# Linear attention in one ladder of eight chunks, a reordered routed stage, normalisation on ScalarE, and earlier expert loads

**Trace summary.** One profiled execution on the slowest core, in us unless ns is written; L12 is line 12 of the kernel. 1 busy time (PEld: TensorE's weight loads), 2 busy tenths in 40 slices (PEclk: granted clock), 3 DMA queues, 4 the chain that ended last, 5 costly groups with the idle time before them and its releaser, 6 DMA issues. The chain is left out here.

```text
span 790.3 us, 13082 instructions
## 1 busy us (share of the span) xinstructions
PE 630.8 (80%) x4746; PEld 421.2 (53%) x4746; DVE 519.6 (66%) x1368; ACT 324.9 (41%) x635; POOL 243.6 (31%) x217
## 2 busy tenths in 40 slices
PE   4797465774888788999889899898888776998786
PEld 3575354652677544232248788787332121986453
DVE  1244979754283577878874888747856888654575
ACT  1231110352555464455423546431333269743064
POOL 6716611414030020100116586624200156700330
PEclk9897777787899856999999999979788999899889
DMA  6852440102000010000010000001200010000002
GB/s 204 284 172 62 121 119 24 71 2 49 8 1 1 1 35 38 0 1 0 1 37 7 8 13 14 8 7 43 91 1 1 1 37 0 1 4 1 1 1 54
DMA packets 18944, 30.06 MB, mean 38 GB/s; under 512 B 6466, under 2 KB 15810, under 8 KB 18242
## 3 DMA queue, kind: packets, MB, share of 16 engines
q1 hardware_dynamic: 16322, 19.80, 8.8%
q0 software_dynamic: 2560, 9.44, 3.8%
HBM read 27.25 MB, written 1.05 MB: 36 GB/s over the span
## 5 line engine op out<-in xcount | busy, mean ns | idle before, releaser
L166 POOL TENSOR_TENSOR norm_rstd<-norm_var,minus_half 128x16 f32<-128x16 f32 x16 | 47.0, 2936 | 302.8 <-DVE norm_var L160 302.8
L1311 ACT ACTIVATE m_g<-PS,w_slot 128x512 f32<-128x512 f32 x96 | 60.8, 685 | 71.8 <-PE PS L1364 71.6
L1253 DVE TENSOR_TENSOR m_gw<-m_g,PS 128x512 f32<-128x512 f32 x96 | 61.0, 676 | 17.4 <-ACT m_g L1311 8.4
L1364 PE MATMUL PS<-m_xT,w_slot 64*128 64x512 f32 x192 | 64.1, 649 | 4.1 <-ACT m_g L1311 4.0
L1388 PE MATMUL PS<-m_gw,w_slot 128*64 128x512 f32 x192 | 57.0, 663 | 1.2 <-DVE m_gw L1253 1.2
L106 PE MATMUL PS<-w_base 128*128 128x128 f32 x342 | 49.8, 298 | 2.9 <-PEq L2770 1.6
L106 PEld LDWEIGHTS PS<-w_base 128*128 128x128 f32 x342 | 42.8, 154 | 10.3 <-issue 7.9
L1372 PE MATMUL PS<-m_gT,m_sel 48*128 48x512 bf16 x96 | 23.5, 404 | 18.8 <-DVE m_gw L1253 14.4
L2156 ACT COPY rat_xf<-PS 64x512 f32<-64x512 f32 x32 | 33.4, 1043 | 5.4 <-PE PS L2209 5.0
L148 DVE BATCH_NORM_STATS2 norm_halves<-H 128x6 f32<-128x64 f32 x256 | 33.8, 209 | 2.1 <-PEq L2770 2.1
L244 POOL DMA_INDIRECT tok_windows<-in_emb,tok_ids x32 | 30.5, 954 | 11.3 <-issue 9.5
(11 more groups left out here) (339 smaller groups left out, 1609.0 us busy)
## 6 DMA issues: line engine op xcount, KB each, us to landing
rff_routed<-in_routed SPq DMA_DIRECT2D x64, 129.0 KB, 2.1
w_slot<-in_w_rat SPq DMA_DIRECT2D x1, 1525.0 KB, 11.9
w_slot<-in_w_win SPq DMA_DIRECT2D x1, 1378.5 KB, 5.8
w_slot<-in_w_m SPq DMA_DIRECT2D x1, 1329.0 KB, 5.7
w_slot<-in_w_early SPq DMA_DIRECT2D x1, 1092.0 KB, 9.1
rat_inv<-in_rat_taps SPq DMA_DIRECT2D x1, 1024.0 KB, 7.5
rat_hf<-in_rat_taps SPq DMA_DIRECT2D x1, 1024.0 KB, 8.0
out<-H SPq DMA_DIRECT2D x8, 128.0 KB, 2.2
```

Of the source, the lines that this page charges most:

```text
L166: nc.gpsimd.tensor_tensor(N.rstd[:], N.var[:], C.minus_half[:], ALU.pow).then_inc(S["norm_rstd"], 1)
L1253: nc.vector.tensor_tensor(gw[:, i % 2, half, :], g[:, i % 2, half, :], gate_bank[half], ALU.mult)\
L1311: nc.scalar.activation(g[:, i % 2, half, :], hid_bank[(n - 1) % 3], ACT.Gelu, bias=b1[:, s:s + 1])\
L1364: nc.tensor.matmul(hid_bank[n % 3], w1[lane(half), s, :], pair_of(xT, pair)[lane(half)], start=True, stop=True).then_inc(S["hid_ps"], 1)
```

**Starting point.**

| what | value |
|---|---|
| median of 3 runs | 790.41 us (786.49 to 791.85) |
| the profiled execution | 792.43 us, its span 790.3 us |
| linear attention, first and last of VectorE's work | 68.0 to 144.2 us |
| routed stage: VectorE's two weight additions | 4.54 us from 145.37 |
| routed stage, last addition to `H` ends | 191.4 us |
| rational convolution, first statistics to VectorE's first work after its eight steps | 636.85 to 675.74 us |

**Task.**

```python
def linear_attention(x, Wq, Wkv, Wproj, bproj):      # 8 heads of 8
    q, k = elu(x @ Wq.T) + 1, elu(x @ Wk.T) + 1      # split into heads
    inv = 1 / maximum(einsum('bhnd,bhd->bhn', q, k.sum(axis=2)), 1e-6)
    context = einsum('bhnd,bhne->bhde', k, v)
    attn = einsum('bhnd,bhde->bhne', q, context) * inv[..., None]
    return merge_heads(attn) @ Wproj.T + bproj

def routed_ffn(x, route, ...):                       # route: one expert per 64 tokens
    h = relu(x @ Wi.T + bi)
    for l in range(2):
        h = relu(h @ Ws[l].T + bs[l] + h @ Wr[l, route].T + br[l, route] + h)
    return h @ Wo.T + bo

def rational_convolution(x, h0, num, den):           # L = 256
    Hr = irfft(rfft(num, L) / rfft(den, L))
    return irfft(einsum('bli,ijl->blj', rfft(x, 2 * L), h0 + rfft(Hr, 2 * L)))[:, :L]

h = h + linear_attention(layernorm(h), ...)
h = h + routed_ffn(layernorm(h), ...)
...
h = h + rational_convolution(layernorm(h), ...)
```

**Modification.** The linear attention becomes a ladder: each engine takes the steps of all eight chunks at a fixed spacing of 28, with no break after four. The denominators are kept once per head (16 columns in place of 128), the attended values are formed with tokens on the partitions and turned by a transpose before the projection, and the output is biased in place in PSUM. ScalarE scales the normalised chunks 4 to 7 and copies the turned values. GpSimd adds the shared weights for all eight chunks in this stage. SyncE reads 48 route numbers in the token stage, and starts the loads of four chunks there after the gather of the fourth chunk; before, it started two after the sixth. In the routed stage the second layer's biases come before the next normalisation. In the rational convolution VectorE centres the four chunks at once, ScalarE scales them, and a copy of ScalarE takes two chunks of one half of the frequencies in place of one chunk of both. The core of the diff:

```diff
+def norm_scale(nc, v, S, N, xc, xn, it):
+
     for w in range(W):
         v.wait_ge(S["norm_centred"], it * W + w + 1)
         v.wait_ge(S["norm_rstd"], it + 1)
         nc.vector.tensor_tensor(xn[:, w], xc[:, w], bcast(N.rstd[:, w * G4:(w + 1) * G4], 2, D), ALU.mult)\
             .then_inc(S["normed"], 1)
...
-            sp.wait_ge(gathered[5], 16 * G4)
-            C.experts.load(sp, (0, 1))
+            C.experts.read_routes(sp, 6 * SEGS)
+            sp.wait_ge(gathered[3], 16 * G4)
+            C.experts.load(sp, (0, 1, 2, 3))
...
-        v1 = sb("v1", [P, W, U, 2, P])
-        cm = sb("cm", [P, W, 2, P])
-        num = sb("num", [P, W, U * P])
-        inv = sb("inv", [P, W, U * P])
+        v1 = sb("v1", [P, W, U, WIDE])
+        cm = sb("cm", [P, W, WIDE])
...
-            C.experts.load(sp, (2, 3, 4, 5, 6, 7))
+            C.experts.load(sp, (4, 5, 6, 7))
...
-            nc.gpsimd.memset(v1[:, :, :, 1, :], 1.0).then_inc(S["ones"], 1)
+            nc.gpsimd.memset(v1[:, :, :, P:WIDE], 1.0).then_inc(S["ones"], 1)
...
-            for c in range(CHUNKS // 2):
+            for c in range(CHUNKS - 1):
                 C.experts.add_shared(pool, nc.gpsimd.tensor_tensor, c)
                 C.experts.add_bias(nc, C, c)
-            norm_rstd(nc, pool, S, C, N, 1)
-            for c in range(CHUNKS // 2, CHUNKS // 2 + 1):
-                C.experts.add_shared(pool, nc.gpsimd.tensor_tensor, c)
-                C.experts.add_bias(nc, C, c)
+                if c == 0:
+                    norm_rstd(nc, pool, S, C, N, 1)
             prepare_next_rstd(nc, pool, C)
+            C.experts.add_shared(pool, nc.gpsimd.tensor_tensor, CHUNKS - 1)
+            C.experts.add_bias(nc, C, CHUNKS - 1)
...
+            def mask_context(c):
+                w = c % W
+                v.wait_ge(S["ctx_ps"], c + 1)
+                nc.vector.tensor_tensor(cm[:, w], PS[w][:, 1, 0:WIDE], C["lin_mask"], ALU.mult).then_inc(S["cm"], 1)
+
+            def divide(c):
+                w = c % W
+                v.wait_ge(S["attn_ps"], c + 1)
+                nc.vector.tensor_scalar(den[:, w], attended(w)[:, :, P:], 1e-6, None, ALU.max).then_inc(S["den"], 1)
+                v.wait_ge(S["den"], c + 1)
+                nc.vector.reciprocal(inv[:, w], den[:, w]).then_inc(S["inv"], 1)
+                v.wait_ge(S["inv"], c + 1)
+                nc.vector.tensor_tensor(a[:, w].rearrange("p u (h d) -> p u h d", d=8),
+                                        attended(w)[:, :, 0:P].rearrange("p u (h d) -> p u h d", d=8),
+                                        bcast(inv[:, w], 3, 8), ALU.mult).then_inc(S["a"], 1)
+
+            def add_output(c):
+                w = c % W
+                v.wait_ge(S["proj_ps"], c + 1)
+                y = groups(PS[w][:, 1, 0:CW])
+                nc.vector.tensor_tensor(y, y, bcast(C["lin_b"], 1, G4), ALU.add).then_inc(S["proj"], 1)
+                v.wait_ge(S["proj"], c + 1)
+                x = groups(H[:, c * CW:(c + 1) * CW])
+                nc.vector.tensor_tensor(x, x, y, ALU.add).then_inc(S["h_new"], 1)
+
+            def then(n):
+                if n == 27:
+                    norm_stats(nc, v, S, hx(1), N, 1)
+                if n == 53:
+                    norm_centre(nc, v, S, hx(1), N, xc)
+                if n == 164:
+                    v.wait_ge(S["h_new"], W)
+                    v.wait_ge(S["normed"], CHUNKS)
+                    prepare_next(nc, v, H, C, True, False)
+                if n == 252:
+                    prepare_next(nc, v, H, C, False, True)
...
-            staircase(v, stages, 6, then)
+            ladder([(34, mask_context), (14, negative_parts), (75, add_output), (22, elu), (54, divide)], 28, then)
+            v.wait_ge(S["h_new"], CHUNKS)
...
+            def normalise(c):
+                if c >= W:
+                    return
+                act.wait_ge(S["norm_centred"], W + c + 1)
+                act.wait_ge(S["norm_rstd"], 2)
+                act.wait_ge(S["xT_ps"], c + 1)
+                for g in range(G4):
+                    at = c * G4 + g
+                    ins = nc.scalar.activation(xn[:, c, g], xc[:, c, g], ACT.Identity, scale=N.rstd[:, at:at + 1])
+                ins.then_inc(S["normed"], 1)
+
+            ladder([(3, copy_xT), (62, copy_aT), (17, copy_v), (19, exponentials), (78, normalise)], 28)
...
+            def context(c):
+                w = c % W
+                pe.wait_ge(S["v1"], c + 1)
+                pe.wait_ge(S["qk"], c + 1)
+                pe.wait_ge(S["ones"], 1)
                 for u in range(U):
-                    ins = nc.tensor.matmul(PS[w][:, 1, 0:2 * P], qk[:, w, 1, u * P:(u + 1) * P],
-                                           v1[:, w, u].rearrange("p a n -> p (a n)"), start=(u == 0),
-                                           stop=(u == U - 1))
+                    ins = nc.tensor.matmul(PS[w][:, 1, 0:WIDE], qk[:, w, 1, u * P:(u + 1) * P], v1[:, w, u],
+                                           start=(u == 0), stop=(u == U - 1))
...
+            def attention(c):
+                w = c % W
+                pe.wait_ge(S["cm"], c + 1)
+                for u in range(U):
+                    ins = nc.tensor.matmul(attended(w)[:, u], qk[:, w, 0, u * P:(u + 1) * P], cm[:, w], start=True,
+                                           stop=True)
...
+            def turn_attended(c):
+                w = c % W
+                pe.wait_ge(S["a"], c + 1)
+                for u in range(U):
+                    ins = nc.tensor.transpose(PS[w][:, 1, u * P:(u + 1) * P], a[:, w, u, :], ident)
+                ins.then_inc(S["aT_ps"], 1)
...
-            stages = [(5, project), (4, attention), (3, context), (1, queries_keys_values), (0, turn_x)]
-            staircase(pe, stages, 6)
+            ladder([(0, turn_x), (30, context), (60, turn_attended), (8, queries_keys), (15, values), (73, project),
+                    (46, attention)], 28)
...
+    def read_routes(self, sp, count):
+
+        sp.wait_ge(self.route_loaded, 16)
+        for at in range(count):
+            self.routes[at] = self.expert_of(sp, at)
...
-                e = sp.value_load(self.route[0:1, at:at + 1], min_val=0, max_val=EXPERTS - 1)
+                e = self.routes.pop(at) if at in self.routes else self.expert_of(sp, at)
...
-            for c in range(CHUNKS // 2 + 1, CHUNKS):
-                pool.wait_ge(C.experts.loaded[c], 16 * SEGS)
-                C.experts.add_bias(nc, C, c)
-            C.experts.add_shared(pool, nc.gpsimd.tensor_tensor, CHUNKS // 2 + 1)
...
-            for c in range(CHUNKS // 2 + 2, CHUNKS):
-                C.experts.add_shared(v, nc.vector.tensor_tensor, c)
...
-                    if l == 0 and ahead:
-                        normalise(it + 1)
-                    elif l == 0:
-                        prepare_next(nc, v, H, C, True, True)
...
+            add_biases(0, 0)
+            add_biases(0, 1)
+            normalise(1)
+            add_outputs(0)
+            v.wait_ge(S["h_new"], W)
+            prepare_next(nc, v, H, C, True, False)
+            next_x = lambda w: groups(chunk_of(H, 0, w))
+            norm_centre(nc, v, C.next_norm.S, next_x, C.next_norm, xc)
+            add_biases(1, 0)
+            norm_scale(nc, v, C.next_norm.S, C.next_norm, xc, xn, 0)
+            add_biases(1, 1)
+            add_outputs(1)
+            v.wait_ge(S["h_new"], CHUNKS)
...
-            def normalise(c):
-                w = c - W
-                at = slice(w * G4, (w + 1) * G4)
-                v.wait_ge(S["xf_ps"], w + 1)
-                nc.vector.tensor_tensor(xc[:, w], x_of(c), bcast(N.mean[:, at], 2, D), ALU.subtract)\
-                    .then_inc(S["norm_centred"], 1)
-                v.wait_ge(S["norm_centred"], c + 1)
-                v.wait_ge(S["norm_rstd"], 2)
-                nc.vector.tensor_tensor(xn[:, w], xc[:, w], bcast(N.rstd[:, at], 2, D), ALU.mult)\
-                    .then_inc(S["normed"], 1)
...
+            norm_centre(nc, v, S, lambda w: x_of(W + w), N, xc)
             for s in range(STEPS):
                 products(s)
-                if 1 <= s < 1 + W:
-                    normalise(s + 3)
-                if s == 5:
+                if s == 0:
                     at_nyquist()
...
+            def normalise(c):
+                w = c - W
+                act.wait_ge(S["norm_centred"], c + 1)
+                act.wait_ge(S["norm_rstd"], 2)
+                act.wait_ge(S["xf_ps"], w + 1)
+                for g in range(G4):
+                    at = w * G4 + g
+                    ins = nc.scalar.activation(xn[:, w, g], xc[:, w, g], ACT.Identity, scale=N.rstd[:, at:at + 1])
+                ins.then_inc(S["normed"], 1)
+
+            for p in range(CHUNKS // 2):
+                if p in (1, 2):
+                    normalise(2 * p + 2)
+                    normalise(2 * p + 3)
+                act.wait_ge(S["xf_ps"], 2 * p + 2)
                 for half in range(2):
```

(166 more changed lines are left out.)

39 lines of the change are left out of this document (16 added, 23 removed).

**Forecast.** All three stages were taken as bound by the order of VectorE's work; 790 - 20 (linear attention) - 8 (routed stage) - 5 (rational convolution) + 3 (token stage) = 760, predicted as 762 us, range 748 to 778.

**After the run.** New time over old: 0.9627, so faster.

The changed kernel takes 761.34 us (median of 10 runs, 760.24 to 762.54) against 791.56 us (786.49 to 793.49) for the kernel before in the same set: a ratio of 0.9627, with a 95% interval of 0.961 to 0.9644.

What follows compares the result with a forecast made beforehand.

Steps and rivals of the forecast that it cites:

- the two gains put too high: Linear attention: 56 us in place of 76, 20 us saved; rational convolution: scaling moved to ScalarE, gain capped at 5 us.
- the gain put too low: Routed stage: second layer's biases ahead of the normalisation and 4.54 us of additions gone from its start, about 8 us saved.
- the cost of 2.9 us that was not there: Token stage: earlier expert loads cost about 3 us, by contention with its last gathers.
- 4 us of GpSimd stalls: Linear attention: part of the 56 us forecast for the stage, beside eight unbroken chunks and some 12 us for one chunk's chain.
- its split: Routed stage: about 8 us lost through biases moved ahead of the normalisation together with 4.54 us of additions gone from its start.
- The rational convolution's cap: Rational convolution: ScalarE's 32 copies of 1,043 ns, with 4 us of scaling added, limit the 7 us gain to 5 us.
- its exception: Rational convolution: the copies cap the gain at 5 us unless the paired writes make them shorter.
- the contention: Token stage: earlier expert loads compete with the last gathers, costing about 3 us.
- the feared cost: Token stage: about 3 us lost to earlier expert loads contending with the last gathers.
- The feared opposite outcome: Whole kernel not faster, 792 us: eight GpSimd additions hold VectorE up (25 us), expert bytes delay gathers 7 us; slower 0.03.

**Why the prediction was right, and where its terms were off.**

The forecast was 762 us, rounded up from 790 less 20 in the linear attention, 8 in the routed stage and 5 in the rational convolution, plus 3 in the token stage. The kernel takes 761.34 us. By stages of the two traces the terms are -16.7, -9.9, -4.6 and +0.1, with 1.2 us given back at the end: the two gains put too high, by 3.7 us together, and the 1.2 us given back were made up by the gain put too low, by 1.9, and the cost of 2.9 us that was not there. That the total came within 1 us is luck; the direction and the order of the terms are not.

**The main cause is the lighter division in the linear attention, as forecast.** VectorE's reciprocal went from 1.75 us to 0.35 a chunk. With a reciprocal of the old width put back in the same place, and nothing else, the kernel took 776.49 us and the stage 77.2 us, against 61.9 with the change and 78.6 before it: that alone gives back 15.3 of the stage's 16.7 us. The unbroken ladder, with the scaling moved to ScalarE and the output added from PSUM, makes room for all eight of GpSimd's weight additions: with the two rounds of before in its place the stage took 89.9 us and the kernel 785.67, because VectorE's operations with two operands in SBUF stood behind the additions for 21 us, against 8.0 in the kernel before. So the stage went from 78.6 to 89.9 us by the additions moved into it, to 77.2 by the ladder and what came with it, and to 61.9 by the lighter division. What the ladder would be worth with five additions was not run.

**The linear attention's size was too hopeful.** The sum had eight steps of 5 us, 12 us for one chunk's chain and 4 us of GpSimd stalls, 56 us. The undisturbed step was 4.74 us, close to the 5, but not for the reason given, that TensorE would pace the stage. At full clock neither engine was busy throughout (in the stretch from 91 us below, TensorE for 10.87 of 14.00 us and VectorE for 9.62, that is 3.7 and 3.3 us of each step), and with 1.76 us of reciprocal put back on VectorE, which by its own idle time could have taken in most of it, each undisturbed step grew by 2.0 us or more. So neither engine's load sets the pace; this fits a chain that runs from TensorE to VectorE and back for each chunk, with the reciprocal as a link of it. Beyond the pace, two steps took 11.2 and 9.0 us, 10.7 us over the pace, of which 4 were foreseen. In the first, VectorE's subtractions stood behind an addition for 4 us; in the second it took 3 us of statistics for the next stage. Each time TensorE ran dry, for 5.50 and 3.32 us, and went on for some 6 us at a granted clock of 0.50 and 0.51. TensorE's timeline in the changed kernel, start and us, with the idle time before it at the end:

```profile
85.04 0.69 PE L553 MATMUL PS<-w_base,lin_a 128*128 128x128 f32 x2 [5.50 <-DVE lin_a L425]
...
86.37 1.06 PE L518 MATMUL PS<-w_slot,lin_xT 128*128 128x128 f32 x4
...
92.38 0.61 PE L518 MATMUL PS<-w_slot,lin_xT 128*128 128x128 f32 x4
```

And the stretches just after the idle time and further on, where the third figure from the end is the granted clock:

```profile
85.00:91.00 6.00, 5.72 (x23) 5.16 (x24) 2.64 (x7) 2.60 (x8) 6.00 (x3) 0.50 0.47 112
91.00:105.00 14.00, 10.87 (x79) 9.45 (x79) 9.62 (x24) 7.42 (x24) 14.00 (x7) 1.00 0.14 37
```

The same four products took 1.06 us at 86.37, at a granted clock of 0.50 (1.2 GHz) behind 5.50 us of idleness, and 0.61 at 92.38, at 1.00 (2.4 GHz). A stall of VectorE is paid twice there. With the subtractions moved ahead of the addition that disturbed them, the first of the two steps fell to 5.5 us, but the additions then met the next statistics, and the stage gained only 2.4 us.

**The routed stage's gain was right in size and wrong in its split.** The forecast gave part of it to 4.5 us of weight additions that left the stage's start. They were not on the path: from the last addition to `H` to the first bias it is 7.0 us before and 6.9 after, with TensorE as the releaser. The new order of VectorE's work makes nearly all of it: with that order alone undone, the stage took 46.9 us in place of 37.3 and the kernel 767.84, 6.5 us back. Since the stage with the new order took 37.3 to 39.1 us in six profiled kernels, the order is worth 8 to 10 us of the stage; why the medians show less is not settled.

**The rational convolution's cap was not the one named.** The forecast took 7 us off VectorE and let ScalarE's copies, of 1,043 ns, cap the gain at 5. The copies did not stand behind VectorE in the kernel before, but level with it: TensorE waited for them in six of eight steps, 6.6 us in all, and VectorE's last products waited for TensorE. Moving the scaling alone would have gained next to nothing there; that is argued from these waits, and no run parted the two. What the forecast named as its exception came true: the copies fell to 598 ns each in the paired form and capped nothing. The forecast also counted the centring as gone from VectorE, which kept it (1.45 us), so some 5.5 us left VectorE (31.79 us busy before, 26.31 after), and the eight steps became 4.6 us shorter. With the stage undone the kernel took 764.21 us, 2.9 us back; whether the rest is given back behind the stage or is chance is not settled.

**The token stage paid nothing for the expert loads, which went out behind the last gather.** The forecast put 3 us on contention with the last gathers. The first load went out at 43.66 us in place of 36.83, since SyncE first read 48 route numbers, and the last gather had been issued at 41.73 (the gathers took 4.0 us to land in the median, 4.2 before). So the contention could hardly arise as foreseen. The stage's DMA share rose from 0.64 to 0.77 and its rate from 199 to 231 GB/s, and it took 65.7 us in place of 65.6. TensorE waited 16.1 us for gathered rows in both kernels, all of it before 25.2 us, and GpSimd issued a gather every 1.25 us in both. What more loads beside the gathers would cost was not measured. With the loads put back to their old places the kernel took 761.20 us: neither the feared cost nor a gain, beyond the 2.7 us that the stage's own window shows.

The feared opposite outcome, all eight additions of GpSimd holding VectorE up, is real in the old order, where the eight additions held it up for 21 us, and was kept out by the new one, where the only long hold was the one of 4 us.

**What to carry to other kernels.**

Price a shrunken operation in the chain of one item by putting its old cost back: here 14.1 us of added work cost 15.3 us of the stage, so a pipeline that showed idle time on every engine still had no slack at that place. Before moving work to GpSimd, list which of VectorE's operations read both operands from SBUF in that stretch, and give them a PSUM operand, another engine, or another time. When work leaves the start of a stage, look who releases the first instruction there; here it was TensorE, and taking 4.5 us of additions away gained nothing. When a transfer is moved up in the program, look in the trace when it starts: here the first load started 6.8 us later, because the numbers for it were read first.

**What the runs showed of the hardware.**

VectorE's operations with two SBUF operands waited out a GpSimd addition of 4.2 us (one addition to `H`: 3.93 us against 0.42), and those with one operand in PSUM did not (0.41 beside the same work). The Trainium skill, SBUF — State Buffer, "Who interferes with whom", states this of an operation with two SBUF inputs against a GpSimd instruction that reads SBUF, and the traces agree. GpSimd's inverse root did not hold them up, though it reads SBUF as well and lasts 2.9 to 3.0 us: four subtractions that ran beside it took 1.45 us, against 1.42 when GpSimd rests. Here the page's sentence says more than the trace shows.

ScalarE copied 64x512 elements in 598 ns where two neighbouring elements are written together, and in 1,041 ns where each element went to a place of its own. The Trainium skill, SBUF — State Buffer, "Door 1: The DMA port swizzle", says that accesses which fall on the same 16-byte line run faster; this points the same way, but no run changed the writes without the reads.
